# Sharing layer norm's sixteen normalised tiles between VectorE and ScalarE

**Profiler page.** The page is one execution under the profiler, slowest core; times in us unless marked ns, Lnnn a source line. Parts: engine busy times, 40 slices in busy tenths (PEclk is TensorE's granted clock), DMA queues, the critical chain, the costliest instruction groups (busy, mean ns, idle before and its releaser), DMA issues.

```text
span 665.2 us, 10686 instructions
## 1 busy us (share of the span) xinstructions
PE 617.3 (93%) x4526; PEld 362.4 (54%) x4526; DVE 395.9 (60%) x574; ACT 215.1 (32%) x345; POOL 187.9 (28%) x127
## 2 busy tenths in 40 slices
PE   2978999989999999999999899999999999999965
PEld 2575577778998465444422265644545535575322
DVE  5997997998763889438435533340012355545987
ACT  4904570000201151122566412146322220042463
POOL 6740004999995006501200000004011100000140
PEclk9997999999999999999999999999999999999998
DMA  6029900068600080716564770004161454600003
GB/s 220 1 47 133 133 7 1 1 96 127 155 2 1 13 291 2 315 38 220 192 228 162 241 224 1 0 1 140 51 135 50 103 131 71 97 12 0 1 1 126
DMA packets 51885, 62.69 MB, mean 94 GB/s; under 512 B 4340, under 2 KB 39860, under 8 KB 50508
## 3 DMA queue, kind: packets, MB, share of 16 engines
q1 hardware_dynamic: 51836, 62.00, 36.6%
HBM read 28.66 MB, written 10.49 MB: 59 GB/s over the span
## 4 chain that ended last, share of the span: by engine, by line
PE 75%; POOL 10%; DVE 6%; ACT 5%; issue 2%; DMA 1%; POOLq 0%; SPq 0%; DVEq 0%
PE psum L1171 8%; PE psum L902 6%; PE psum L1151 6%; PE psum L1007 6%; PE psum L1129 4%; PE psum L1237 4%; PE psum L946 4%; POOL arena L2370 4%; PE psum L844 4%; PE psum L1201 3%; PE psum L1112 3%; POOL arena L2384 2%; PE psum L1044 2%; PE psum L912 2%; PE psum L1187 2%; PE psum L1090 2%
## 5 line engine op out<-in xcount | busy, mean ns | idle before, releaser
L902 PE MATMUL psum<-arena 128*128 128x128 f32 x800 | 92.8, 274 | 7.1 <-DVE arena L503 5.8
L902 PEld LDWEIGHTS psum<-arena 128*128 128x128 f32 x800 | 86.9, 140 | 13.4 <-DVE arena L503 10.7
L503 DVE TENSOR_TENSOR arena<-arena,psum 128x2048 f32<-128x2048 f32 x37 | 82.0, 2283 | 15.7 <-PE psum L902 12.6
L1171 PE MATMUL psum<-arena 32*32 32x450 f32 (+2 forms) x1728 | 56.7, 563 | 0.0
L1788 DVE TENSOR_SCALAR arena<-psum 128x512 f32<-128x512 f32 x16 | 9.9, 685 | 66.5 <-PE psum L1171 66.5
L503 POOL TENSOR_TENSOR arena<-arena 128x2048 f32<-128x2048 f32 x13 | 47.6, 3690 | 0.8 <-PE psum L902 0.8
L2234 ACT ACTIVATE arena<-psum 128x512 f32<-128x512 f32 x32 | 18.9, 598 | 73.1 <-PE psum L1187 73.1
L1151 PE MATMUL psum<-arena 128*128 128x512 f32 x96 | 41.9, 594 | 0.0
L1007 PE MATMUL psum<-arena 128*128 128x496 f32 (+1 forms) x96 | 40.5, 583 | 0.0
L1171 PEld LDWEIGHTS psum<-arena 32*32 32x32 f32 x1728 | 27.3, 103 | 19.6 <-issue 12.9
L2418 POOL MEMSET arena<- 128x256 f32 x1 | 0.3, 313 | 114.6 <-DVE arena L1401 114.6
(11 more groups left out here) (251 smaller groups left out, 1111.0 us busy)
## 6 DMA issues: line engine op xcount, KB each, us to landing
arena<-arena SPq DMA_DIRECT2D x98, 128.0 KB, 3.0
arena<-fc_w_dram SPq DMA_DIRECT2D x10, 1024.0 KB, 8.8
bounce<-arena SPq DMA_DIRECT2D x32, 256.0 KB, 2.5
arena<-bounce SPq DMA_DIRECT2D x32, 256.0 KB, 4.9
arena<-arena SPq DMA_DIRECT2D x16, 480.0 KB
arena<-x_dram SPq DMA_DIRECT2D x4, 512.0 KB, 5.1
out_dram<-arena SPq DMA_DIRECT2D x3, 512.0 KB, 2.6
arena<-sp_w_dram SPq DMA_DIRECT2D x1, 1152.0 KB
```

Of the source, the lines that this page charges most:

```text
L503: return eng.tensor_tensor(prods[n % NB].rearrange("p (x g c) -> p x g c", g=GH, c=CG), shifted(hf, j, i), weight, ALU.mult)
L902: m = pe.matmul(psum[:, 4 * hf + xx // 4, xx % 4 * P:(xx % 4 + 1) * P], prods[n % NB][:, xx * P:(xx + 1) * P], ident, start=(first and xx ...
L1171: m = pe.matmul(to[:, :, ys[0]:ys[1], xs[0]:xs[1]], conv_w[n % 3][rows, s, f, :], at[:, :, ys[0] + dy:ys[1] + dy, xs[0] + dx:xs[1] + dx], ...
```

**Starting point.**

| | before |
|---|---|
| time, median of 3 runs | 668.63 us (666.06 to 669.96) |
| the profiled execution's own time | 666.97 us |
| its span | 665.2 us |
| TensorE matmuls, busy | 617.3 us, 93% |
| VectorE, busy | 395.9 us, 60% |
| ScalarE, busy | 215.1 us, 32% |
| GpSimd, busy | 187.9 us, 28% |
| mean granted TensorE clock | 0.987 |

**Computes.**

```python
x1 = depthwise_conv3x3(group_norm(x)) + dw_b       # 2 images x 1024 pixels x 256 channels
x1 = (x1 - mean_c(x1)) / sqrt(var_c(x1) + eps)     # layer norm over the channels
x1 = gelu(x1 * ln_g + ln_b)
offset = x1 @ off_w + off_b                        # 288 columns
mask = softmax((x1 @ mask_w + mask_b).reshape(N, H, W, G, P), -1)   # 144 columns
out = deformable_sample(xproj, offset, mask) @ out_w + out_b
x = x + out
```

**Change tried.** Of each four tiles VectorE normalises two and ScalarE two, the latter by an activation with scale and bias. ScalarE does its two tiles of the first three groups ahead of the GELUs, and those of the last group between the second and the third GELU. A back-turn waits for both engines. The wait of VectorE's tiles for the biases `ln_nb` goes by a semaphore that ScalarE waits for too. Two semaphores that later stages use again get another base count.

```diff
-        s_parts, parts_base, s_spd, spd_base = s_shz, 2, s_lnv, 1
+        s_parts, parts_base, s_spd, spd_base = s_shz, 2, s_lnv, 2
+        s_x1a, spr_base = s_spr, 8
...
             def turn_back(t):
                 q, k = divmod(t, 2)
-                pe.wait_ge(s_x1n, 4 * (q + 1))
+                pe.wait_ge(s_x1n, 2 * (q + 1))
+                pe.wait_ge(s_x1a, 2 * (q + 1))
...
-            me.link(v.scalar_tensor_tensor(ln_nb, ln_mv[:, :, 0], -1.0, ln_rs, ALU.mult, ALU.mult))
-            for t in range(XX):
-                v.tensor_scalar(x1n[:, t, :], tiles[:, t, :], ln_rs[:, t:t + 1], ln_nb[:, t:t + 1],
-                                ALU.mult, ALU.add).then_inc(s_x1n, 1)
+            v.scalar_tensor_tensor(ln_nb, ln_mv[:, :, 0], -1.0, ln_rs, ALU.mult, ALU.mult).then_inc(s_lnv, 1)
+            dve.wait_ge(s_lnv, 2)
+            for q in range(4):
+                for t in (4 * q, 4 * q + 1):
+                    v.tensor_scalar(x1n[:, t, :], tiles[:, t, :], ln_rs[:, t:t + 1], ln_nb[:, t:t + 1],
+                                    ALU.mult, ALU.add).then_inc(s_x1n, 1)
...
             load_table(ACT.Gelu)
+            tiles = psum[:].rearrange("p t (u c) -> p (t u) c", c=C)
+
+            def normalise_pixels(q):
+                for t in (4 * q + 2, 4 * q + 3):
+                    a.activation(x1n[:, t, :], tiles[:, t, :], ACT.Identity, scale=ln_rs[:, t:t + 1],
+                                 bias=ln_nb[:, t:t + 1]).then_inc(s_x1a, 1)
+
+            act.wait_ge(s_lnv, 2)
+            for q in range(3):
+                normalise_pixels(q)
             for t in range(8):
+                if t == 2:
+                    normalise_pixels(3)
                 q, k = divmod(t, 2)
                 act.wait_ge(s_back, t + 1)
                 a.activation(g1cm[:, k, 4 * q:4 * q + 4, :], psum[:, t, :].rearrange("p (x q) -> p x q", x=4), ACT.Gelu,
```

More of the change, by code:

```diff
@@ L1646, in _ @@
                 copied, even, odd = sp_tmp[b]
-                dve.wait_ge(s_spr, 3 * b + 1)
+                dve.wait_ge(s_spr, spr_base + 3 * b + 1)
                 dve.wait_ge(s_sp, 4 * b + 2)
@@ L1656, in _ @@
                 v.tensor_tensor(odd, odd, psum[:, part_bank(b, 3), :], ALU.subtract).then_inc(s_spd, 1)
-                dve.wait_ge(s_spr, 3 * b + 2)
+                dve.wait_ge(s_spr, spr_base + 3 * b + 2)
                 me.add(v.tensor_reduce(rsums[:, 0, b], hidden[:, b, :, 0:W:2], AX.X, ALU.add))
-                dve.wait_ge(s_spr, 3 * b + 3)
+                dve.wait_ge(s_spr, spr_base + 3 * b + 3)
                 me.link(v.tensor_reduce(rsums[:, 2, b], hidden[:, b, :, 1:W:2], AX.X, ALU.add))
```

**Forecast.** TensorE's gapless back-turns and offset matmuls, to 82.06 us, were taken as the path, waiting at first for four normalised tiles. Starting 0.7 us earlier, with half or all kept, takes 0.4 to 0.7 from 668.63: 668.0 us, range 665.6 to 670.0.

**Effect.** About level: a run takes 0.27% less time than it did.

| | before | after |
|---|---|---|
| time, median of 22 runs each | 667.50 us (665.87 to 670.97) | 666.45 us (664.34 to 669.33) |
| ratio, with its 95% interval | | 0.9973 (0.9961 to 0.9986) |
| the profiled execution's own time | 666.97 us | 668.00 us |
| its span | 665.2 us | 666.3 us |
| VectorE, busy | 395.9 us | 392.4 us |

By the ratio the kernel is faster by 0.27%, 1.8 us of 667.5, with an interval of 0.9 to 2.6 us. The ratio is not the quotient of the two medians: these lie 1.05 us apart, and the means of the same executions (667.93 and 666.46) 1.47 us, with a standard error of 0.4. So the size of the gain is known only to between one and two microseconds. By each of the three it is more than 0.7 us, the most that was forecast, though by the medians not by much.

The account below looks back on a forecast made before the run.

Parts of the forecast that it names:

- the first four tiles hold the path and the other twelve are hidden: VectorE's normalising from 50.45 us: TensorE waits only for four tiles, done near 52.3 us; the other twelve cost nothing.
- the start moves 0.7 us: TensorE's first back-turn: with two tiles each from VectorE and ScalarE, it starts at about 51.7 us instead of 52.41.
- ScalarE's GELUs cost nothing behind its tiles: ScalarE's first two GELUs, after its six tiles, end near 54.9 us; TensorE needs them only at 55.5.
- the price of the clock: TensorE at half clock until 57 to 60 us: an earlier rise keeps the whole 0.7 us, an unmoved one half.
- The first branch: TensorE's clock rise comes earlier with its start, so the whole 0.7 us is kept.
- The other side: ScalarE normalises at 0.8 us a tile, TensorE's first offsets slip from 55.98 to 57.3 us, time 669.9; no separate chance given.

**Why the prediction was right in its direction and too small.**

The forecast was 668.0 us, 0.4 to 0.7 below the median known then, most likely within half a per cent. The time went down by 0.27% (0.14 to 0.39%), 1.8 us (0.9 to 2.6): inside half a per cent and in the direction named, but about three times the middle of the forecast, and its interval begins above the forecast's upper end. By the medians, which lie 1.05 us apart, it is twice the middle. The forecast time itself, 668.0, is 1.55 us above the 666.45 measured; 1.13 us of that is no part of the reasoning, as the median of three runs from which it was taken off, 668.63, lies that far above the median of 22, 667.50.

The main cause is TensorE's earlier start on the back-turns. With VectorE still doing only eight of the sixteen tiles and only the start put back (the first back-turn made to wait until the time of before), the ratio to the kernel before was 1.0004 (0.9981 to 1.0028): the gain was gone. With only the first four tiles shared and the clock back as late after the start as before, the long run of offset matmuls started 10.69 us after the normalising began instead of 11.28, 0.59 us sooner by the start alone. What the clock adds to that is far less certain; it is taken up below.

- That the first four tiles hold the path and the other twelve are hidden: right. Sharing the first four alone moved the start from 1.96 to 1.40 us after the normalising began, as the whole change did, and measured 0.9984 (0.9965 to 1.0002). It holds at half clock: with eighteen filler matmuls in TensorE's gap in the kernel before, the first group was turned back at full clock and TensorE then waited 0.72 us for the second.
- That the start moves 0.7 us: right in size, 52.41 to 51.75 us in the traces, of which 0.56 is the change's own. ScalarE took 0.47 us a tile (2.83 for six) where 0.4 was estimated.
- That ScalarE's GELUs cost nothing behind its tiles: right at half clock. TensorE went from back-turns to offset matmuls without waiting for them. In the changed kernel with eighteen filler matmuls in TensorE's gap, which kept the clock up, TensorE did wait 1.09 us for these GELUs, so the slack was the slow clock's.
- The step that failed is the price of the clock: that if its rise comes earlier with the start, the whole 0.7 us is kept, and if it stays where it is, half. This took the clock's return to move by the start's 0.7 us at most, and 0.7 us to be the most that can be had. The first branch is what the trace with only the first four tiles shared shows (the clock was back 5.52 us after the start, where it had been 5.45, and the start's 0.59 us was kept). In the profiled executions of the kernel before and of the changed one the return moved by 3.16 us, from 57.86 to 54.70; TensorE's work at half clock went from 5.45 to 2.95 us, which is worth half of 2.50, 1.25 us. With the 0.66 that makes 1.91 of the 1.96 us by which the long run of offset matmuls started earlier.
- The other side, ScalarE as slow at normalising as at a GELU (0.8 us), did not come about: 0.47 us.

The mean granted clock of whole executions does not settle how much of the gain is the clock's. It was 0.9855 over the 58 executions of the kernel before that were timed beside the experiments (mean time 667.89 us) and 0.9873 over the 22 after (666.46); with the start put back 0.9852 over 12, with only the first four tiles shared 0.9876 over 10. But this mean also counts half clock at which TensorE has nothing to do. Between 46 and 62 us the granted clock was 0.68 before, and 0.79 both with the change and with only the first four tiles shared; yet in the last TensorE worked 5.52 us at half clock, almost as long as before, and had the higher mean because the clock fell late, at 51.08 us, while it was idle. One less the clock, times the span, is 9.66 us before and 8.46 after. The difference, 1.2 us with a standard error of 0.5, takes every half-clocked microsecond for one that TensorE holds up. Among the 58 executions a clock lower by 0.001 went with 0.37 us more; at that price, an estimate, the clock has 0.65 of the 1.43 us between the means, and the other 0.8 us is near the start's own 0.59.

What stays open is how much of the clock's part the change can claim. In four traces TensorE's time at half clock after its start was 5.45 (before), 2.95 (after), 5.78 (start put back) and 5.52 us (first four only, with the early start). So the early start does not by itself bring the early clock, and one long and one short stretch with it cannot give a rate. The start's 0.56 us is shown in both traces that have it. That the gain is more than the start's part rests on the ratio's lower end of 0.9 us and on the means, 1.47 us apart with a standard error of 0.4. That an earlier start makes the short stretch likelier would account for the rest, but it was argued and not shown; that it is chance in these executions is not ruled out.

The Trainium skill, "TensorE: Matmul & The Clock Gate", section "What's actually happening", says that the chip watches activity in windows that run free of the kernel, so that the same kernel can have a different number of slow matmuls from run to run. The traces agree as far as they go, though they are of two kernels, the changed one and the one with only the first four tiles shared: in both TensorE started 1.40 us after the normalising began, and it worked 2.95 and 5.52 us at half clock. The windows themselves are in no trace here.

**What to carry to other kernels.**

Where an engine starts cold, price a shift of its start as two terms: the shift itself, and the clock's return, which did not keep a fixed delay here (2.95 to 5.78 us) and in one pair of traces was worth twice the shift. A single profile of such a kernel is one draw. The mean granted clock of an execution is a weak guide to what the clock cost, as it counts the time in which TensorE is idle too; count the time that TensorE works at half clock on the path. Before filler matmuls are put in, look at how many matmuls a call becomes (here two) and whether the feed behind them has gaps of its own, since the clock can fall again there.

**What the runs showed of the hardware.**

The clock's fall after TensorE went idle varied as much as its return. With matmuls over near 45.3 us it fell at 47.6 us in the kernel before; with them over near 45.9 us, in the kernel with only the first four tiles shared, it fell at 51.08, 1.3 us ahead of the restart. It also fell with TensorE partly at work: in the kernel before with eighteen filler matmuls in TensorE's gap at 54.86 us, after 53.15 to 54.25 us of back-turns between two waits. And in layer 1, at the same place of the program, it stayed up in the profiled execution of the kernel before and fell for some 10 us in that of the change, after matmuls with waits of 0.5 us between them; the chain of waits, 1.93 us ahead there, was 1.70 us behind after it. That is 3.6 us, at least twice what the change gives. The sharing alone does not bring it: with only the start put back and with only the first four tiles shared the clock stayed up there, and in the kernel before with eighteen filler matmuls it fell (0.72 in 378 to 384 us).
